# A fused transformer decoder layer on one core: the setup ahead of the first batch in another order

## The chip, the core and the metric

The kernel runs on one core of a Trainium2 chip. The metric is the device time of one execution in microseconds (us). The engines are named as in the profile: PE is TensorE's matmul side and PEld its weight loads, DVE is VectorE, ACT is ScalarE, POOL is GpSimd, SP is the sync engine that issues most of the transfers. A letter q behind an engine (SPq, ACTq) marks its instruction queue, where transfers are issued. TensorE's clock has two levels, 1.2 and 2.4 GHz; the profile gives the granted share, 0.50 or 1.00.

## What is computed

A decoder layer over 16 batches of 256 tokens with 256 channels, with a layer norm behind each of its three parts:

```
x = layernorm(x + attn(x))          # 16 heads of 16, causal, rotary factors by head index
x = layernorm(x + xattn(x, ctx))    # 16 heads of 64, causal, ALiBi slopes; K and V from ctx
x = layernorm(x + ffn(x))           # rows quantised to int8, one int8 256x256 matmul
q = query @ Wq + bq;  k = key @ Wk + bk;  v = value @ Wv + bv      # Wq, Wk, Wv: 256x1024
logits = q k^T / sqrt(64) + causal + slope[h] * (i - j)
out = softmax(logits) v @ Wo + bo                                  # Wo: 1024x256
```

## The kernel before

All weights stay in SBUF. A 32-bit weight or activation is split into a high part (a copy in a shorter 32-bit format) and a low part (raw minus high), and a product is three matmuls: high by high, low by high and high by low. The first attention's weights (`w1`: Q, K and V side by side, 256 columns each) are first rotated by the rotary factors (`rope`, for Q and K), then split.

Every engine runs the same program of "bodies". `body(-1)` makes Q, K and V of batch 0 for the first attention (units `qq`, `kk`, `vv`). `rest_of_setup` follows. Then `body(0)` to `body(17)` each walk through 32 steps. In steps 0 to 15 of body i stand the 16 heads of the first attention of batch i ("kind 1"), in steps 16 to 31 those of the second attention of batch i-1 ("kind 2"). Body 0 has therefore no heads in its second half. Between the heads stand units of projection from the table `UNITS` (step, name, offset of the batch): `q0` to `q3`, `k0` to `k3`, `v0` to `v3` for the second attention, `o1` and `o2` for the output projections, `x1T` for the turned output of the first layer norm. A unit takes one of two PSUM banks, `proj_bank0` and `proj_bank1`, in turn; PE fills it (`proj_full`), ACT or DVE takes it (`proj_taken`). All engines run their own list strictly in order and wait on semaphores.

Q and K of the first attention take a detour: ACT copies them with their bias into `qk1`, then three bf16 parts of each are made (ACT the high one, POOL subtracts it in `high_less`, ACT copies the middle one, POOL subtracts again in `middle_less`). SP stores the parts in DRAM (`store_parts`, L459) and loads them back as "stacks" `q_st` and `k_st`, twelve loads of 128 KB (`load_stack`, L471). A body's first scores (L1106) wait for all twelve.

A group of heads ends with this way: sums inverted and turned on DVE (L885), stored and spread by SP (L437, L450), `y1T` on DVE, `o1` on PE (L1012), layer norm on DVE and POOL, `x1T` on PE (L989), its split on ACT and DVE, then `q0` of the next body.

`rest_of_setup` waits for the last of 22 loads (`loaded_rest`), then ACT makes the high parts of Wk, Wv, Wo and Wq, and DVE first scales Wq by head (16 instructions, L761) and then makes the four low parts (L768 to L775), and adds the biases that PE has multiplied by the weights (L972).

Of the kernel before, what the change touches and what calls it, by code (L numbers as in the profile page):

```python
# [57 lines left out]
EARLY = ("k2", "v2", "k3", "v3")  # L58
EARLY_STEP = 26
MIDDLE_STEPS = (14, 16)  # L60
O2_STEPS = (6, 7, 8, 9)
# [94 lines left out]
def units_of(i):  # L156

    units = [(step, what, n % 2) for n, (step, what, off) in enumerate(UNITS)
             if there(i + off) and not (isinstance(i, int) and i + off == 0 and what in EARLY)]
    if isinstance(i, int) and i == 0:  # L160
        units += [(EARLY_STEP, what, (n + 1) % 2) for n, what in enumerate(EARLY)]
        units.sort(key=lambda u: u[0])
    return units
# [11 lines left out]
def bank_use(i, what, back=0):  # L175

    if isinstance(i, int):
        body = i - back
        return uses_before(0 if body == 1 and what in EARLY else body, what)

    bank, first = uses_before(LOOP_FROM - back, what)
    per_body = sum(u[2] == bank for u in units_of(LOOP_FROM))
    assert uses_before(LOOP_FROM + 1 - back, what) == (bank, first + per_body)
    return bank, per_body * i + (first - per_body * LOOP_FROM)
# [14 lines left out]
def build(nc, x, xT_in, cT_in, w_attn, bqk, bqk_swapped, bv1, w_proj, b_proj, wq, bq, wk, bk, wv, bv, wo, bo,  # L199
# [11 lines left out]
    with ExitStack() as stack:  # L211
# [37 lines left out]
        rel_mask = sb("rel_mask", [P, T])  # L249
        minus_round = sb("minus_round", [P, 1])  # L250
# [70 lines left out]
        loaded_first = sem("loaded_first")  # L321
        tables_loaded = sem("tables_loaded")
        loaded_rest = sem("loaded_rest")
# [45 lines left out]
        FIRST_LOADS, TABLE_LOADS, REST_LOADS = 5, 2, 22  # L369

        ROTATED = 2
        LOW_PARTS = ROTATED + 2
        FIRST_SETUP = LOW_PARTS + 3
        SCALED = FIRST_SETUP + H + 1
        SETUP = SCALED + 2 + 4 + 2
# [249 lines left out]
        def _(act):  # L627
# [74 lines left out]
            def body(i):  # L702
                for t in range(STEPS):
# [11 lines left out]
                    for what in units_at(i, t):  # L715
                        unit(i, what)
# [528 lines left out]
```

## Time and profile before

| | |
|---|---|
| three runs | 1088.02, 1088.62, 1090.86 us, median 1088.62 |
| the profiled execution | 1084.99 us, of which 1083.2 us are the span of the trace |
| granted TensorE clock, mean | 0.982 |
| busy share of the span | PE 92%, PEld 77%, DVE 77%, ACT 66%, POOL 34% |
| first scores of body 0, of body 1 | 42.64 us, 88.38 us |
| a body in the steady part | 61.9 us |

The table is read with the program's order in mind: a body in the middle of the run is full of PE work, and the two stretches ahead of the first scores of body 0 and of body 1 are not.

### The profile page before, as it was taken

The page shows a single profiled execution, that of the slowest core. Times are in us where ns is not written, and L with a number is a line of the kernel's source. Part 1 is how long each engine was busy: PE and PEld are TensorE (multiplying, and loading weights), DVE is VectorE, ACT ScalarE, POOL GpSimd, SP SyncE. Part 2 cuts the span into 40 slices and gives each one's busy share as a digit, 9 for nine tenths or more (in the row PEclk, how much of TensorE's full clock was granted, in tenths as well). Part 3 has the DMA queues.
Part 4 walks back from the last instruction along what each step waited for, and adds up shares of the span by engine and source line. Part 5 has one row for each costly group of instructions (what it writes and reads, how often), then busy time and mean ns, then how long its engine had stood idle before and what let it go on. Part 6 is the DMA issues. An engine that isn't in the chain of part 4 may idle for free.

```text
span 1083.2 us, 27275 instructions
## 1 busy us (share of the span) xinstructions
PE 993.2 (92%) x8728; PEld 828.8 (77%) x8728; DVE 833.2 (77%) x3347; ACT 718.0 (66%) x2624; POOL 364.3 (34%) x408
## 2 busy tenths in 40 slices
PE   2578999999999999999999999999999999999883
PEld 2367688887878788887978888797878878787752
DVE  2845777979788787978788787978878787889583
ACT  3647667676766777676776867676677767676360
POOL 2140424333342333433242433334233333222322
PEclk9789999999999999999999999999999999999996
DMA  8533332505152341505133250514234150511010
GB/s 281 104 75 54 84 87 60 120 16 127 41 118 63 80 101 42 112 29 130 51 86 95 60 121 13 129 41 110 71 80 101 38 112 23 130 31 42 21 43 19
DMA packets 66477, 85.03 MB, mean 79 GB/s; under 512 B 21024, under 2 KB 51872, under 8 KB 63264
## 3 DMA queue, kind: packets, MB, share of 16 engines
q1 hardware_dynamic: 65904, 83.29, 32.1%
q8 instruction: 71, 1.16, 0.5%
q14 instruction: 70, 0.57, 0.2%
q10 hardware_dynamic: 432, 0.01, 0.0%
HBM read 65.17 MB, written 18.09 MB: 77 GB/s over the span
## 4 chain that ended last, share of the span: by engine, by line
PE 73%; DVE 9%; DMA 5%; issue 5%; POOL 3%; ACT 2%; SPq 2%; DVEq 0%; POOLq 0%
PE proj_bank L997 20%; PE probsT_bank L1124 13%; PE out_bank L1156 12%; PE score_bank L1113 8%; PE proj_bank L1005 8%; PE proj_bank L1087 6%; DVE masked L862 3%; PE score_bank L1106 3%; PE proj_bank L1012 3%; DMA k_st<-parts_dram 2%; DVE probsT L901 2%; POOL y2T_l L553 2%; SPq L471 1%; DVE recip L895 1%; DMA recip_dram<-recip_t 1%
## 5 line engine op out<-in xcount | busy, mean ns | idle before, releaser
L709 ACT ACTIVATE probs<-masked,neg_max 128x128 f32<-128x128 f32 (+1 forms) x1024 | 456.4, 448 | 242.3 <-DVE neg_max L862 238.8
L901 DVE COPY probsT<-probsT_bank 128x384 f32<-128x384 f32 x512 | 260.0, 549 | 59.6 <-PE probsT_bank L1124 59.3
L1124 PE MATMUL probsT_bank<-ident,probs 128*128 128x128 f32 x1536 | 217.5, 277 | 5.5 <-ACT probs L709 3.9
L1124 PEld LDWEIGHTS probsT_bank<-ident,probs 128*128 128x128 f32 x1536 | 172.0, 141 | 31.0 <-issue 15.4
L709 ACT ACTIVATION_READ_ACCUMULATOR probs<-masked,neg_max 128x1 f32 x1024 | 194.5, 190 | 0.0
L862 DVE CUSTOM_DVE_ANT_0 masked<-score_bank,mask 128x128 f32<-128x128 f32 (+1 forms) x512 | 152.3, 353 | 48.4 <-PE score_bank L1106 44.9
L862 DVE CUSTOM_DVE_ANT_0 masked<-score_bank,rel_mask 128x128 f32<-128x128 f32 (+1 forms) x512 | 152.3, 352 | 45.8 <-PE score_bank L1113 42.5
L1156 PE MATMUL out_bank<-probsT,v 128*32 128x256 f32 (+3 forms) x2048 | 146.9, 334 | 17.9 <-DVE probsT L901 17.9
L1156 PEld LDWEIGHTS out_bank<-probsT,v 128*32 128x32 f32 (+1 forms) x2048 | 92.5, 124 | 75.7 <-DVE probsT L901 26.1
L1113 PE MATMUL score_bank<-k,q 64*128 64x128 f32 (+1 forms) x1024 | 118.5, 350 | 2.1 <-DVE neg_max L862 2.0
L551 POOL CAST y2T_h<-recip 128x512 fp32r<-128x512 f32 x64 | 39.9, 623 | 197.0 <-DVE recip L895 197.0
L527 POOL TENSOR_SCALAR ln_v<-ln_mv 128x2 f32<-128x2 f32 x48 | 10.5, 219 | 260.4 <-DVE ln_mv L794 260.4
L1113 PEld LDWEIGHTS score_bank<-k,q 64*128 64x128 f32 x1024 | 67.1, 186 | 28.6 <-issue 19.3
L1087 PE MATMUL proj_bank<-wo_h,y2T_h 128*128 128x256 f32 x256 | 79.1, 309 | 8.7 <-POOL y2T_l L553 8.7
L862 DVE DVE_READ_ACCUMULATOR2_ANT neg_max<- 128x1 f32 x1024 | 84.3, 82 | 0.1
L553 POOL TENSOR_TENSOR y2T_l<-recip,y2T_h 128x512 fp32r<-128x512 f32 x64 | 82.0, 1281 | 5.1
L997 PE MATMUL proj_bank<-cT_h,wk_h 128*128 128x256 f32 x256 | 77.9, 304 | 1.1 <-ACT q L693 1.1
L1106 PE MATMUL score_bank<-k_st,q_st 96*128 96x128 bf16 (+1 forms) x512 | 65.2, 250 | 14.5 <-DMA k_st<-parts_dram 11.8
L997 PE MATMUL proj_bank<-x1T_h,wq_h 128*128 128x256 f32 x256 | 77.5, 303 | 0.9 <-ACT q L693 0.9
L1087 PE MATMUL proj_bank<-wo_l,y2T_h 128*128 128x256 f32 x256 | 72.5, 283 | 0.0
L1087 PE MATMUL proj_bank<-wo_h,y2T_l 128*128 128x256 f32 x256 | 72.4, 283 | 0.0
L997 PE MATMUL proj_bank<-cT_l,wk_h 128*128 128x256 f32 x256 | 72.1, 282 | 0.0
(119 smaller groups left out, 2137.1 us busy)
## 6 DMA issues: line engine op xcount, KB each, us to landing
recip<-recip_dram SPq DMA_DIRECT2D x128, 128.0 KB, 2.9
parts_dram<-parts SPq DMA_DIRECT2D x32, 384.0 KB, 3.2
q_st<-parts_dram SPq DMA_DIRECT2D x96, 128.0 KB, 4.3
k_st<-parts_dram SPq DMA_DIRECT2D x96, 128.0 KB, 4.5
xT_raw<-in_xT SPq DMA_DIRECT2D x16, 256.0 KB, 3.5
x_in<-in_x SPq DMA_DIRECT2D x16, 256.0 KB, 3.5
cT_raw<-in_cT SPq DMA_DIRECT2D x16, 256.0 KB, 4.0
recip<-recip_dram SPq DMA_DIRECT2D x128, 32.0 KB, 1.9
```

The source lines that it names most:

```text
L551: nc.gpsimd.tensor_copy(y2T_hl[0][:, p:p + 2], y).then_inc(y2_split, 1)
L553: nc.gpsimd.tensor_tensor(y2T_hl[1][:, p:p + 2], y, y2T_hl[0][:, p:p + 2].bitcast(f32), ALU.subtract).then_inc(y2_split, 1)
L709: done = nc.scalar.activation(probs[:, t % HEAD_SLOTS, lo:hi], masked[:, t % 2, lo:hi], ACT.Exp, bias=neg_max[:, t % 2, q:q + 1], scale=-1 ...
L862: done = nc.vector.tensor_tensor_reduce(out=masked[:, t % 2, lo:hi], in0=score_bank[t % 2][:, lo:hi], in1=(mask1 if kind == 1 else rel_mas ...
L901: nc.vector.tensor_copy(probsT[:, copy_slot(t)], probsT_bank[t % 2][:, 0:SC]).then_inc(turned_copied, 1)
L997: done = nc.tensor.matmul(pb[:, n * T:(n + 1) * T], w_hl[w][:, k, col:col + P], src_hl[s][:, k], start=(m == 0), stop=(m == len(steps) - 1))
L1005: done = nc.tensor.matmul(out_ap, src_hl[s][:, k, q * P:(q + 1) * P], w_hl[w][:, k, lo:hi], start=(m == 0), stop=(m == len(steps) - 1))
L1087: done = nc.tensor.matmul(proj_bank[bank_n][:, q * C:(q + 1) * C], y2T_hl[s][:, k, q * P:(q + 1) * P], wo_hl[w][:, k], start=(half == 0 an ...
L1106: done = nc.tensor.matmul(score_bank[e][:, lo:hi], q_st[:, h + e, q * P:(q + 1) * P], k_st[:, h + e, 0:hi - lo], start=True, stop=True)
L1113: done = nc.tensor.matmul(score_bank[e][:, lo:hi], q2[r:r + D2, h // 2, q * P:(q + 1) * P], k2[r:r + D2, h // 2, 0:hi - lo], start=True, s ...
L1124: done = nc.tensor.transpose(probsT_bank[t % 2][:, c * P:(c + 1) * P], probs[:, t % HEAD_SLOTS, c * P:(c + 1) * P], ident[:])
L1156: done = nc.tensor.matmul(ob[r:r + m, col + lo:col + T], v, probsT[:, copy_slot(t + g - h), plo:phi], start=opens and kt == 0, stop=closes ...
```

## The change

- **Loads.** `w1` comes in three loads (Q's third first), `rope` goes from SP's queue to the head of ACT's. The context `cT_raw` of batch 0, `wk` and `wv` come early. Wq, the eight pieces of Wo and seven smaller tensors are issued by `late_loads`, which SP runs between body -1 and body 0, behind the twelve stack loads. Each group has its own semaphore.
- **Splits.** DVE no longer scales Wq; ACT multiplies by `q_scale` where it copies Q out of PSUM (`scale=q_scale[:, p:p + 1]`, a second per-partition operand beside the bias, in each of the 128 such copies). The splits of Wq and Wo (high and low) are POOL's, in `split_weights`, at 512 to 2048 elements a partition an instruction. POOL also splits the context of batch 0 at once.
- **Parts of batch 0.** DVE makes what POOL made (`first_parts`); `middle` on ACT stands ahead of `kk`.
- **Units.** `k0`, `k1`, `v0`, `v1` of batch 0 (`FIRST`) run ahead of the first scores; `k2`, `v2`, `k3`, `v3` (`EARLY`) at steps 17 to 21 of body 0 instead of step 26. The banks alternate in bodies -1 and 0 too.
- **Bias of Wo.** The eight matmuls of `bv` by the raw Wo and what follows stand at step 22 of body 0 (`end_of_setup`), ahead of `o1`.
- **Table.** ACT runs one small exponential on `warm` at the start, so its table is loaded there.

```diff
-EARLY = ("k2", "v2", "k3", "v3")
-EARLY_STEP = 26
+EARLY = {"k2": 17, "v2": 18, "k3": 20, "v3": 21}
+FIRST = ("k0", "k1", "v0", "v1")
+END_STEP = 22
...
+            load_w1(0)
+            sp.dma_start(xT_raw[:], tiles(xT_in[0])).then_inc(xT_loaded, 16)
+            load_w1(1)
+            load_w1(2)
+            sp.dma_start(cT_raw[:], tiles(cT_in[0])).then_inc(cT_loaded, 16)
             sp.dma_start(ident[:], ident_in).then_inc(ident_loaded, 16)
...
+            def late_loads():
+
+                sp.dma_start(wq_raw, tiles(wq)).then_inc(wq_loaded, 16)
+                for dst, src in (
                     *((raw, wo[k * P:(k + 1) * P]) for k, raw in enumerate(wo_raw)),
...
+            split(cT_hl, cT_raw, cT_loaded, cT_split, 0)
...
+            def split_weights():
+
+                pool.wait_ge(setup_dve, BIAS_ADDED)
+                residual(0)
+                pool.wait_ge(wq_loaded, 16)
+                nc.gpsimd.tensor_copy(wq_hl[0][:], wq_raw).then_inc(weights_split, 1)
+                pool.wait_ge(weights_split, 1)
+                nc.gpsimd.tensor_tensor(wq_hl[1][:], wq_raw, wq_hl[0][:].bitcast(f32), ALU.subtract
+                                        ).then_inc(weights_split, 1)
+                pool.wait_ge(loaded_late, 16 * LATE_LOADS)
+                for n, raw in enumerate((x1, x2, ln_t[0], ln_t[1])):
...
+            act.wait_ge(setup_pool, 1)
+            nc.scalar.activation(warm[:], minus_half[:], ACT.Exp)
...
+                        if what[0] == "q":
+                            done = nc.scalar.activation(q2[:, p], of, ACT.Identity, bias=bq_c[:, p:p + 1],
+                                                        scale=q_scale[:, p:p + 1])
...
+            rotate(0, 0)
+            rotate(0, 1)
+            rotated_sum(0)
+            dve.wait_ge(w1_loaded[1], 16)
+            rotate(1, 0)
+            low_part(0)
+            rotate(1, 1)
+            rotated_sum(1)
+            low_part(1)
+            low_part(2)
...
-                for h in range(H):
-                    of_head = wq_raw[:, :, h * D2:(h + 1) * D2]
-                    nc.vector.tensor_scalar(of_head, of_head, float(q_scales[h]), None, ALU.mult).then_inc(setup_dve, 1)
...
+                pe.wait_ge(setup_dve, K_LOW)
+                for what in FIRST:
+                    if what == "v0":
+                        pe.wait_ge(setup_dve, V_LOW)
+                    unit(-1, what)
```

On DVE, at the end of the setup, there stood before (each row is an instruction: line, operation, output<-inputs; `wk_l` is the low part of Wk, `k2`, `v2`, `q2`, `x1`, `x2` and `ln_t` hold raw weights during the setup):

```order
L763 CAST ident_b<-ident 128x128
L764 CAST probs<-wf_w 128x512
L768 TENSOR_TENSOR wk_l<-k2,wk_h 128x2048 [waits setup_act]
L768 TENSOR_TENSOR wv_l<-v2,wv_h 128x2048 [waits setup_act]
L771 TENSOR_TENSOR wo_l<-x1,wo_h 128x256 [waits setup_act]
L771 TENSOR_TENSOR wo_l<-x1,wo_h 128x256
L771 TENSOR_TENSOR wo_l<-x2,wo_h 128x256 x2
L771 TENSOR_TENSOR wo_l<-ln_t0,wo_h 128x256 x2
L771 TENSOR_TENSOR wo_l<-ln_t1,wo_h 128x256 x2
L775 TENSOR_TENSOR wq_l<-q2,wq_h 128x2048 [waits setup_dve,setup_act]
L781 TENSOR_TENSOR bp_b<-bp_b,out_bank0 128x256 [waits bias_products]
L781 TENSOR_TENSOR bo_b<-bo_b,out_bank1 128x256
```

On DVE, at the same place, there stands now:

```order
L815 CAST ident_b<-ident 128x128 [waits wf_loaded,ident_loaded]
L816 CAST probs<-wf_w 128x512
L822 TENSOR_TENSOR qk1<-qk1,parts 128x512 [waits proj_taken0]
L824 TENSOR_TENSOR parts<-qk1,parts 128x512 [waits parts_ready]
L822 TENSOR_TENSOR qk1<-qk1,parts 128x512 [waits proj_taken1]
L824 TENSOR_TENSOR parts<-qk1,parts 128x512 [waits parts_ready]
L831 TENSOR_TENSOR wk_l<-k2,wk_h 128x2048 [waits setup_act]
L831 TENSOR_TENSOR wv_l<-v2,wv_h 128x2048 [waits setup_act]
L833 TENSOR_TENSOR bp_b<-bp_b,out_bank0 128x256 [waits bias_products]
```

The low parts of Wo and Wq have left DVE, and the four subtractions for batch 0's parts have come to it.

On POOL, from the split of batch 0's input on, there stood before:

```order
L536 TENSOR_TENSOR xT_l<-xT_raw,xT_h 128x512 [waits xT_split]
L560 TENSOR_TENSOR qk1<-qk1,parts 128x512 [waits proj_taken1]
L567 TENSOR_TENSOR parts<-qk1,parts 128x512 [waits parts_ready]
L560 TENSOR_TENSOR qk1<-qk1,parts 128x512 [waits proj_taken1]
L567 TENSOR_TENSOR parts<-qk1,parts 128x512 [waits parts_ready]
L534 CAST xT_h<-xT_raw 128x512 [waits xT_loaded,proj_full1]
L536 TENSOR_TENSOR xT_l<-xT_raw,xT_h 128x512 [waits xT_split]
L621 TENSOR_TENSOR resid1<-x_in,bp_b 128x512 [waits x_loaded,setup_dve]
```

On POOL, from the same split on, there stands now:

```order
L552 TENSOR_TENSOR xT_l<-xT_raw,xT_h 128x512 [waits xT_split]
L550 CAST cT_h<-cT_raw 128x512 [waits cT_loaded]
L552 TENSOR_TENSOR cT_l<-cT_raw,cT_h 128x512 [waits cT_split]
L550 CAST xT_h<-xT_raw 128x512 [waits xT_loaded,proj_full0]
L552 TENSOR_TENSOR xT_l<-xT_raw,xT_h 128x512 [waits xT_split]
L561 TENSOR_TENSOR resid1<-x_in,bp_b 128x512 [waits x_loaded,setup_dve]
L569 CAST wq_h<-q2 128x2048 [waits wq_loaded]
L571 TENSOR_TENSOR wq_l<-q2,wq_h 128x2048 [waits weights_split]
L576 CAST wo_h<-x1 128x512 [waits loaded_late]
L578 TENSOR_TENSOR wo_l<-x1,wo_h 128x512 [waits weights_split]
```

The context's split stands right behind the input's, and the long splits of Wq and Wo (three more pairs for Wo follow) stand ahead of batch 1's parts in POOL's queue.

On PE, at the end of body 0, there stood before, behind the last of eight K and V units:

```order
L1005 MATMUL proj_bank0<-wv_l,cT_h 128x512
L989 MATMUL proj_bank1<-ident,x1 128x128 [waits ln_steps0,proj_taken1]
L989 MATMUL proj_bank1<-ident,x1 128x128 x3
L1106 MATMUL score_bank0<-k_st,q_st 128x128 [waits stacks_loaded,max_ready]
L1106 MATMUL score_bank0<-k_st,q_st 128x256
```

On PE, at the same place, there stands now, behind `v3`:

```order
L1083 MATMUL proj_bank1<-wv_l,cT_h 128x512
L1059 MATMUL score_bank1<-x1,bv_c 128x256 [waits loaded_late]
L1059 MATMUL score_bank1<-x1,bv_c 128x256
L1059 MATMUL score_bank1<-x2,bv_c 128x256 x2
L1059 MATMUL score_bank1<-ln_t0,bv_c 128x256 x2
L1059 MATMUL score_bank1<-ln_t1,bv_c 128x256 x2
L1090 MATMUL proj_bank0<-wp,y1T 128x256 [waits out_taken,proj_taken0]
L1090 MATMUL proj_bank0<-wp,y1T 128x256 x3
L1067 MATMUL proj_bank1<-ident,x1 128x128 [waits ln_steps0,proj_taken1]
L1067 MATMUL proj_bank1<-ident,x1 128x128 x3
L1186 MATMUL score_bank0<-k_st,q_st 128x128 [waits stacks_loaded,max_ready,setup_dve]
L1186 MATMUL score_bank0<-k_st,q_st 128x256
```

No K or V unit stands between `o1` (the rows with `y1T`) and the first scores of body 1 any longer; four of the eight, and the bias matmuls of Wo, stand ahead of `o1`.

## Rows read from the trace of the kernel before

**Rows 1.** Busy time by stretch, a steady body (columns: PE, PEld, DVE, ACT, POOL, clock, DMA).

```profile
272.00:333.00 61.00, 59.64 (x539) 50.48 (x536) 50.23 (x204) 43.10 (x162) 22.14 (x25) 1.00 0.33 80
```

**Rows 2.** The chain that ended last, in order of time: start, duration, what.

```profile
2.71 6.23 DMA probsT<-in_rope
...
24.18 3.91 DMA parts_dram<-parts
...
33.11 9.40 DMA k_st<-parts_dram
42.64 0.49 PE score_bank L1106 x2
...
78.98 9.27 DMA k_st<-parts_dram
88.38 0.34 PE score_bank L1106 x2
```

**Rows 3.** The timeline of the setup: start, duration, what, idle before it.

```profile
4.57 0.61 POOL L534 CAST xT_h<-xT_raw 128x512 fp32r<-128x512 f32 x1 [2.67 <-DMA xT_raw<-in_xT]
5.26 1.26 POOL L536 TENSOR_TENSOR xT_l<-xT_raw,xT_h 128x512 fp32r<-128x512 f32 x1
...
11.68 1.28 ACT L634 ACT_TABLE_LOAD   x1 [11.68 <-DVE probsT L745]
...
13.73 2.06 DVE L751 TENSOR_TENSOR w_l<-probsT,w_h 128x512 fp32r<-128x512 f32 x3
...
14.55 0.55 PE L997 MATMUL proj_bank<-xT_h,w_h 128*128 128x256 f32 x1 [14.55 <-DVE w_l L751]
...
17.49 0.84 ACT L677 ACTIVATE qk<-proj_bank,bqk_r 128x256 f32<-128x256 f32 x2 [2.51 <-PE proj_bank L997]
...
22.99 1.16 POOL L567 TENSOR_TENSOR parts<-qk,parts 128x512 bf16<-128x512 f32 x1 [2.69 <-ACT parts L722]
```

**Rows 4.** The timeline of the setup's second half.

```profile
27.38 3.39 PE L972 MATMUL out_bank<-x,bv_c 128*128 128x256 f32 x8
...
40.85 0.41 DVE L781 TENSOR_TENSOR bo_b<-bo_b,out_bank 128x256 f32<-128x256 f32 x1
```

**Rows 5.** The timeline from body 0's last heads to body 1's second pair of scores.

```profile
59.92 1.17 POOL L560 TENSOR_TENSOR qk<-qk,parts 128x512 f32<-128x512 f32 x1 [17.32 <-ACT parts L677]
...
66.01 2.79 PE L1156 MATMUL out_bank<-probsT,v 128*32 128x256 f32 x32 [0.89 <-DVE probsT L901]
...
73.48 1.99 PE L1012 MATMUL proj_bank<-wp,y1T 128*128 128x256 f32 x8 [1.82 <-DVE y1T L895]
...
78.42 1.71 DVE L800 TENSOR_SCALAR x<-ln_t,ln_mv,ln_r 128x256 f32<-128x256 f32 x2 [1.15 <-POOL ln_r L529]
...
86.66 0.60 PE L989 MATMUL proj_bank<-ident,x 128*128 128x128 f32 x4
...
91.77 0.51 PE L1106 MATMUL score_bank<-k_st,q_st 96*128 96x128 bf16 x4
```

**Rows 6.** Two lines of DVE over the run: durations min/median/max in ns.

```profile
L853 DVE TENSOR_SCALAR y_out<-y_out x16: 385/1486/1487, 174.8 to 1072.3; 128x512 f32<-128x512 f32 x16
L940 DVE TENSOR_TENSOR ln_t<-ln_t,x x16: 686/702/704, 187.4 to 1077.0; 128x512 f32<-128x512 f32 x16
```

**Rows 7.** Two lines of ACT over the run, same columns.

```profile
L693 ACT ACTIVATE q<-proj_bank,bq_c x128: 452/468/482, 90.5 to 1024.7; 128x256 f32<-128x256 f32 x128
L659 ACT COPY v<-proj_bank x32: 364/373/379, 25.8 to 925.2; 128x256 f32<-128x256 f32 x32
```

**Rows 8.** Busy time by stretch, as in rows 1: loads, and TensorE's clock.

```profile
15.00:20.00 5.00, 3.34 (x19) 3.05 (x19) 0.79 (x2) 1.57 (x4) 0.86 (x1) 1.00 1.02 412
38.00:39.00 1.00, 0.00 (x0) 0.00 (x0) 1.00 (x3) 0.00 (x0) 0.00 (x0) 0.50 1.06 131
66.00:68.00 2.00, 1.99 (x24) 1.04 (x28) 0.00 (x0) 0.62 (x1) 1.29 (x2) 0.50 0.08 16
88.00:90.00 2.00, 1.62 (x14) 1.50 (x15) 1.81 (x9) 0.47 (x3) 0.00 (x0) 1.00 0.96 302
```

More of the change, by code:

```diff
@@ L158, in units_of @@
     units = [(step, what, n % 2) for n, (step, what, off) in enumerate(UNITS)
[L159 to L163, printed above, removed]
+             if there(i + off) and not (i + off == 0 and (what in EARLY or what in FIRST))]
+    if i > 0:
+        return units
+    units += [(STEPS, what, 0) for what in FIRST] if i < 0 else [(step, what, 0) for what, step in EARLY.items()]
+    units.sort(key=lambda u: u[0])
+    return [(step, what, (n + i + 1) % 2) for n, (step, what, _) in enumerate(units)]
 def uses_before(i, what):
@@ L175, in bank_use @@
 def bank_use(i, what, back=0):
[L177 to L184, printed above, removed]
+    body = i - back
+    if body == 1 and what in EARLY or body == 0 and what in FIRST:
+        body -= 1
+    return uses_before(body, what)
 def units_at(i, t):
@@ L249, in build @@
         rel_mask = sb("rel_mask", [P, T])
+        warm = sb("warm", [P, QT])
         minus_round = sb("minus_round", [P, 1])
@@ L508, in body @@
                 spread_recip(i, 24)
-            bodies(sp, body)
+            bodies(sp, body, late_loads)
             sp.wait_ge(out_stored, 16 * NB + 16)
@@ L624, in _ @@
-            bodies(pool, body, lambda: pool.wait_ge(loaded_rest, 16 * REST_LOADS))
+                    if there(i) and there(i + 1) and t == 27:
+                        pool.wait_ge(ln_steps[0], LN_VECTOR * i + 1)
+                        residual(i + 1)
+            bodies(pool, body, split_weights)
         @block.scalar
         def _(act):
-            for dst, src in ((rope_col[:], rope_col_in), (bqk_c[:, 0], bqk), (bqk_c[:, 1], bqk_swapped)):
-                act.dma_start(dst, src).then_inc(loaded_first, 16)
@@ L714, in body @@
                         take_integers(i - 2)
+                    if t in MIDDLE_STEPS and not there(i):
+                        middle(0, MIDDLE_STEPS.index(t))
                     for what in units_at(i, t):
                         unit(i, what)
[L717 to L722 removed]
+                    if t in MIDDLE_STEPS and there(i) and there(i + 1):
+                        middle(i + 1, MIDDLE_STEPS.index(t))
             bodies(act, body, rest_of_setup)
@@ L820, in unit @@
                     dve.wait_ge(resid_ready, b + 1)
+                    if what == "o1" and not there(i - 1):
+                        dve.wait_ge(weights_split, WO_SPLIT)
                     nc.vector.tensor_tensor(ln_t[n][:], halves, resid[:], ALU.add).then_inc(taken, 1)
```

241 lines of the change are left out of this document (134 added, 107 removed).

## The prediction, made before the changed kernel ran

> **What bounds the kernel now.** The busy time by stretch comes first: a body in the steady part has 59.64 us of PE work in 61 us [rows 1]. There PE is the bound, and an edit of the setup changes nothing in it. Time can only be won where PE waits, and the chain that ended last shows where: it runs to the first scores of body 0 at 42.64 us and to those of body 1 at 88.38 us through the last `k_st` load, 9.40 us and 9.27 us long, both times [rows 2]. What is worth anything is thus the time at which body 1's first scores start; behind them stands nearly the same PE work as before. The first scores of body 0 have two gates close together: the last `k_st` load lands at 33.11 + 9.40 = 42.51 us, and DVE's setup ends at 40.85 + 0.41 = 41.26 us [rows 2, 4]. Taking the four low parts from DVE alone would give nothing. The stacks have to be early, and they hang on Q's parts: stored from 24.18 us, landed at 28.09 us, and from there the twelve loads take 14.4 us to 42.51 us [rows 2]. Ahead of the parts stand the landing of `rope` at 2.71 + 6.23 = 8.94 us [rows 2], the rotation, the table load (1.28 us from 11.68 us), three low parts from 13.73 us, PE's `qq` from 14.55 us and ACT's copies from 17.49 us [rows 3].
>
> **Until Q's parts are ready (24.15 us before, 22.99 + 1.16 [rows 3]).**
> - Loads. 320 KB had landed at 4.57 us [rows 3], 1600 KB at 8.94 us [rows 2], some 290 KB a us. Now Q's third and `rope` are the first 512 KB, on two queues: 4.57 + 192 / 290 = 5.2 us instead of 8.94 us, which is -3.7 us.
> - Table and order. Before, PE started 14.55 - 8.94 = 5.6 us behind the landing. Now the table load (1.28 us) is off this way, and Q's low part stands right behind the first rotation of K; as the rotations stay as long, I take -1.4 us.
> - Parts. From ACT's start to the finished parts of Q it took 24.15 - 17.49 = 6.66 us [rows 3], since `middle` stood behind `kk` and the subtractions were POOL's at 1.16 us. Now it is ACT's four copies (a pair takes 0.84 us, the four some 1.6 us), twice DVE's 0.69 us (one of the low parts in the row of three takes a third of 2.06 us), ACT's 0.6 us for the middle part, and four hand-overs of some 0.05 us, 3.8 us: -2.9 us.
> - Sum -8.0 us. ACT hands Q's and K's parts on in turn, and K's follow by some 3 us as before, hidden by the issue of the first six stack loads.
> - POOL beside DVE. The splits of `xT` and now also `cT` (twice 0.61 + 1.26 us = 3.7 us [rows 3]) fall into DVE's rotations, which before met none. DVE's one-input operation in SBUF is held for the whole of POOL's: 385 ns alone, 1486 ns beside [rows 6]. The rotations have two SBUF inputs. The only such operation beside POOL in the trace is L940, which starts some 0.15 us before the end of a split and stays at 702 ns against 686 ns [rows 6]: no hold seen, but an overlap too short to rule one out. Bounds 0 and +3.7 us; I take the middle, +1.8 us.
> - The Trainium skill, "SBUF — State Buffer", on the shared port pair, says that GpSimd and a VectorE operation with two SBUF inputs exclude each other for a whole instruction where GpSimd reads SBUF. By that the term would be 3.5 us rather than 1.8 us.
> - The store of Q's parts (3.91 us) at some 18 us meets the tail of the loads: 4.9 MB instead of 7 MB stand ahead of it, and the last stretch of loading moves 412 GB/s [rows 8]; it is through at about 18 us. Bounds 0 and +2 us, taken +0.5 us.
>
> The stacks need their 14.4 us as before; the late loads are issued behind them on the same queue. First scores of body 0: -8.0 + 1.8 + 0.5 = -5.7 us, at some 36.9 us. The other gate is `v1` of batch 0: behind K's parts come ACT's casts and DVE's low parts of Wk and Wv, some 8 us in all, then two V units of 1.45 to 2.9 us each and a copy, by a rough count at 33 to 35 us. It is near, and takes over if the stacks gain more than 2 us beyond this.
>
> **Body 0.** Its heads are bound by ACT and DVE and stay. `kk` no longer waits for `qq`'s bank, and PE comes warm from the K and V units: bounds 0 and -0.6 us, taken -0.4 us. POOL now has Wq's and Wo's splits there: by four times and once the 512-element instructions, (0.61 + 1.26) x 8 = 15 us, plus 2.6 us for Wq's MB to land behind the stacks. It is free 17.6 us after the first scores and is wanted for batch 1's parts 17.3 us after them, as before (59.92 us [rows 5]); ACT asks for the result only 3 us later, so I take 0.
>
> **From body 0's heads to body 1's scores.** Measured from the last heads, the stacks of batch 1 land as before, at 88.25 us on the old scale [rows 2], since SP's list there keeps its order. Beside it runs `o1`. Before, PE did the last P times V at 66.01 us, `vv`, then waited for `y1T` till 73.48 us, and its K and V units came behind [rows 5]. Now P times V, five units and the Wo bias stand ahead of `o1`. A unit takes (91.77 - 88.87) / 2 = 1.45 us (two Q units fill that stretch [rows 5]). Sum on the old scale: 66.0 + 1.5 + 5 x 1.45 - 0.9 (`k2` begins in the gap before) + bias 3.4 to 6.8 (four of its eight matmuls took 3.39 us at half clock [rows 4]) + 2.0 = 79.3 to 82.7 us, plus 3 us if the clock is at 0.50 in the first 6 us as it was at 66 us [rows 8]. From the end of `o1` to `x1` it took 80.13 - 75.47 = 4.66 us, from the turn at 86.66 us to the split 2.0 us [rows 5]. That makes 86.0 to 92.4 us against the stacks' 88.25 us. Bounds 0 and +3.7 us; taken +0.4 us, the middle case ending about level.
>
> **TensorE's clock at body 1.** Before, PE worked up to 87.3 us and met the scores at 1.00 [rows 5, 8]. Now it has only the 0.60 us turn in some 6 us. In the setup, idle behind its bias matmuls, it stood at 0.50 at 38 us [rows 8]. The two Q units then take 5.1 us rather than 2.9 us, ACT waits for the first of them, and the second pair of scores, 3.39 us behind the first before, comes some 2.3 us later. Bounds 0 and +2.9 us, taken +2.3 us.
>
> **The scale operand.** A copy of 128x256 from PSUM takes 373 ns plain and 468 ns with a bias per partition [rows 7]: an operand costs 0.094 us, and 128 copies of Q now have one more, 12.0 us of ACT. PE, at 59.64 of 61 us [rows 1], covers it in the steady bodies, where ACT has 18 us free. Only body 1's first half is bound by ACT. Bounds 0 and +12.0 us, taken +0.5 us.
>
> **Sum:** -5.7 - 0.4 + 0.4 + 2.3 + 0.5 = -2.9 us. The profiled execution of 1084.99 us (a span of 1083.2 us and 1.8 us around it) would become 1082.1 us. It lies 3.6 us below the median of the three runs, 1088.6 us, so the median becomes 1085.7 us, -0.27%. About 0.3%, or 3.3 us, is what a measurement of this kernel can tell from no change, so the forecast stands just inside that line.
>
> **The rivals.**
> 1. DVE is not held by POOL, or the clock at body 1 stays up. Without the hold -4.7 us, 1083.9 us; with both -7.0 us, 1081.6 us. For it: L940's 702 ns. Against it: L853's 1486 ns, and the long gap of PE.
> 2. DVE is held throughout (+3.7 us) and the rest stands: -1.0 us, 1087.6 us, no difference to be measured. The rule of the Trainium skill named above is this case.
> 3. Slower: POOL is late. ACT's `middle` for batch 1 stands ahead of the exponentials of the last head, so once POOL ends its Wo splits more than about 2.5 us behind my figure, each us more moves the last sums, the stacks and everything behind. It decides against the change from 2.5 + 2.9 + 3.3 = 8.7 us on; at 10 us the median would be 1093.2 us. For it: its long queue waits for the last of fifteen late loads. Against it: in the old setup 3 MB of weights went at over 400 GB/s.
> 4. The scale operand shows in each body. Wholly exposed, +11.5 us, 1097.2 us; against it speaks what PE covers [rows 1].
> 5. The gain goes nowhere since the DVE or PE gate of body 0 holds 41 us: 1088.6 us or a little over. Against it: ten us of low parts have left DVE.
>
> **Chances.** The forecast's neighbourhood, -4.5 to -1.5 us, has 0.40; rival 1 0.30; rival 2 0.18; rival 3 0.05, rival 4 0.03, rival 5 0.04. About half of the forecast's share lies beyond 3.3 us, with nearly all of rival 1: faster by over 0.3% 0.48; within 0.3% 0.43 (the other half, rivals 2 and 5); slower by over 0.3% 0.09, from 3 and 4 and a little for what has not been seen. The range takes in both ends of rival 1 and rival 2: 1080.8 to 1089.0 us. As cases of both signs do not share the chance, it needs no second one.
>
> **What the new profile would show.** DVE's first instruction at 5 to 6 us; PE's `qq` at 9.5 to 13.5 us; the rotations at some 0.3 us each, or a few over 1 us where POOL's splits lie (rival 2). Q's parts stored near 18 us; the chain still through `k_st` before both first scores, at 35 to 39 us and 46 us later. A PE clock of 0.50 for some us from body 1's first scores, with the second pair 5 to 6 us behind the first. ACT's Q copies at 560 ns. I am wrong if the first scores of body 0 wait for DVE or PE, if ACT waits for POOL in body 0's last heads, or if body 1's first scores wait for `x1T`.

## The result, and the profile after

| | before | after |
|---|---|---|
| runs | 1088.41 us (1088.02 to 1090.86, 4) | 1072.78 us (1070.60 to 1074.31, 4) |
| ratio | | 0.9846, 95% interval 0.9829 to 0.9862 |
| profiled execution, span | 1084.99 us, 1083.2 us | 1073.42 us, 1071.6 us |
| first scores of body 0, of body 1 | 42.64 us, 88.38 us | 39.70 us, 84.20 us |
| a steady body | 61.95 us | 60.83 us |

The kernel became 15.6 us faster, five times the forecast and outside its range. The last line of the table is the surprise: a body that the forecast called untouched became 1.1 us shorter. The two profiled executions are 11.6 us apart. Up to POOL's second add of the second residual (165.17 us before, 164.50 us after) the changed kernel gains 0.7 us; in the fourteen stretches between this add and the last one it gains 13.2 us; and behind the last one it loses 2.3 us (62.3 us for 60.1 us), for which no cause was looked for.

The setup first. The chain that ended last, in the changed kernel (start, duration, what; it answers to [rows 2]):

```profile
2.15 6.20 DMA bqk_c<-in_bqk_swapped
8.45 1.03 DVE bqk_t L800
...
14.87 2.92 PE proj_bank L1075 x12
17.81 0.84 ACT qk L713 x2
...
24.99 0.37 SPq L476
...
30.55 9.01 DMA k_st<-parts_dram
39.70 0.51 PE score_bank L1186 x4
...
75.15 8.92 DMA k_st<-parts_dram
84.20 0.80 PE score_bank L1186 x4
```

DVE does not start at 5 to 6 us but at 8.45 us, and what it waits for is the smallest load of all, 2 KB of biases that stand behind `rope` on ACT's queue. `rope` itself and Q's third of `w1` had landed long before. Both were issued at 0.72 us; the last number is the time in us from there to the landing:

```profile
probsT<-in_rope ACTq DMA_DIRECT2D x1, 256.0 KB, 4.2
probsT<-in_w_attn SPq DMA_DIRECT2D x1, 256.0 KB, 4.5
```

All five loads count on one semaphore, and DVE waits for the last of them. The timeline of the setup after (start, duration, what, idle before) answers to [rows 3]:

```profile
7.50 0.61 POOL L550 CAST xT_h<-xT_raw 128x512 fp32r<-128x512 f32 x1 [5.59 <-DMA xT_raw<-in_xT]
8.19 1.26 POOL L552 TENSOR_TENSOR xT_l<-xT_raw,xT_h 128x512 fp32r<-128x512 f32 x1
8.45 1.02 DVE L800 TENSOR_TENSOR bqk_t<-bqk_c,rope_col 128x8 f32<-128x8 f32 x1 [8.45 <-DMA bqk_c<-in_bqk_swapped]
...
10.42 1.52 POOL L552 TENSOR_TENSOR cT_l<-cT_raw,cT_h 128x512 fp32r<-128x512 f32 x1
...
10.74 1.55 DVE L782 TENSOR_TENSOR probs<-probsT 128x128 f32<-128x128 f32 x2
...
13.27 0.48 DVE L782 TENSOR_TENSOR probs<-probsT 128x128 f32<-128x128 f32 x2
...
20.79 0.69 DVE L824 TENSOR_TENSOR parts<-qk,parts 128x512 bf16<-128x512 f32 x1 [0.69 <-ACT parts L741]
```

A product of 8 elements takes DVE 1.02 us while POOL's subtraction runs, and a pair of rotations 1.55 us beside the context's split against 0.48 us alone. So DVE with two SBUF inputs is held until POOL's instruction ends, as in rival 2.

At body 1's first scores the busy time by stretch (as [rows 8]) shows the clock at its lower level (0.50), behind a wait in which PE had only the turn to do (the four matmuls of the first row); the second pair starts at 89.47 us, 5.3 us behind the first:

```profile
82.00:84.00 2.00, 1.08 (x4) 0.71 (x4) 0.20 (x1) 0.59 (x1) 1.26 (x1) 0.52 0.73 142
84.20:86.20 2.00, 2.00 (x11) 1.94 (x12) 1.49 (x9) 0.69 (x3) 0.00 (x0) 0.50 0.66 225
86.20:88.20 2.00, 2.00 (x11) 2.00 (x10) 0.00 (x0) 0.89 (x4) 0.00 (x0) 0.50 0.00 0
```

Now the steady part. One body, measured from POOL's add of the second residual to the next such add, in the kernel before (it refines [rows 1], whose window of 61.00 us was shorter than a body):

```profile
413.05:475.00 61.95, 60.58 (x547) 51.11 (x546) 50.74 (x207) 44.07 (x164) 22.73 (x27) 1.00 0.34 79
```

and the same body after:

```profile
408.08:468.91 60.83, 60.44 (x547) 50.98 (x546) 50.01 (x207) 44.36 (x164) 22.75 (x26) 1.00 0.35 81
```

PE has as many matmuls and nearly the same work in 1.12 us less. What PE waited for over the whole run before (us in total, times, longest):

```profile
PE out_bank L1156 <- DVE probsT L901: 17.9, 22, 1.0
```

and after:

```profile
PE out_bank L1236 <- DVE probsT L963: 3.3, 7, 0.7
```

That wait sits at one place, once a body. The timeline there, before (`y_out<-y_out` is DVE's quantise, `x<-x,bf_b` POOL's add of the third residual, `probsT` the copy for which P times V waits):

```profile
421.44 1.18 POOL L560 TENSOR_TENSOR qk<-qk,parts 128x512 f32<-128x512 f32 x1
...
422.50 0.21 DVE L885 STREAM_TRANSPOSE recip_t<-recip_h 128x32 f32<-128x32 f32 x1
422.56 1.28 POOL L581 TENSOR_TENSOR x<-x,bf_b 128x512 f32<-128x512 f32 x1
422.63 1.49 DVE L853 TENSOR_SCALAR y_out<-y_out 128x512 f32<-128x512 f32 x1
...
424.05 1.01 DVE L901 COPY probsT<-probsT_bank 128x384 f32<-128x384 f32 x2
425.11 1.51 PE L1156 MATMUL out_bank<-probsT,v 128*32 128x256 f32 x32 [1.05 <-DVE probsT L901]
```

and after:

```profile
416.64 1.17 POOL L600 TENSOR_TENSOR qk<-qk,parts 128x512 f32<-128x512 f32 x1
...
417.59 0.50 DVE L915 TENSOR_SCALAR y_out<-y_out 128x512 f32<-128x512 f32 x1
417.77 1.46 POOL L621 TENSOR_TENSOR x<-x,bf_b 128x512 f32<-128x512 f32 x1
418.02 1.01 DVE L963 COPY probsT<-probsT_bank 128x384 f32<-128x384 f32 x2
419.08 1.51 PE L1236 MATMUL out_bank<-probsT,v 128*32 128x256 f32 x32
```

Before, POOL's add begins 0.07 us ahead of the quantise and DVE is held until about its end: 1.49 us. After, the quantise begins 0.18 us ahead, takes 0.50 us, and POOL's add is the one that is held, 1.46 us for 1.28. Both instructions wait for the same earlier step of DVE (the division, L847), which is done 2 us before, so that wait orders nothing. POOL comes to its add straight from `high_less` (idle 0), DVE to the quantise straight from the transpose; their order is a tie that hundredths decide. The held one costs PE 1.0 us where it is DVE's, and nothing where it is POOL's.

This is what the Trainium skill, "SBUF — State Buffer", section "SBUF: two separate sides", says of the shared port pair: where a VectorE instruction in a 2-port perf mode or with two SBUF inputs meets one of GpSimd, whichever starts first has it for the whole instruction, and the other waits. The trace agrees in both directions, with 1.49 us for the held quantise and 1.46 us for the held add.

The changed program has in its steady bodies the same instructions in the same order on PE, DVE, POOL and SP. Two things differ there: the scale operand on ACT, and the 8 byte tile `warm`, which lies in the middle of the list of tiles and moves every tile behind it by 32 bytes. A third could be the phase that the new setup hands on. The experiments separate the three.

### The profile page after: what moved, and what is told of

It is laid out like the page before. It is cut to its first block, busy times and chain, and to the rows that moved or that the text cites. A ratio compares the mean times of both kernels' runs of the same rounds, so it can differ in the third digit from the quotient of the medians.

```text
span 1071.6 us, 27259 instructions
## 1 busy us (share of the span) xinstructions
PE 997.4 (93%) x8728; PEld 833.7 (78%) x8728; DVE 819.6 (76%) x3326; ACT 721.8 (67%) x2620; POOL 374.7 (35%) x414
## 4 chain that ended last, share of the span: by engine, by line
PE 70%; DVE 11%; DMA 7%; issue 4%; POOL 3%; ACT 2%; SPq 2%; ACTq 0%; DVEq 0%; POOLq 0%
PE proj_bank L1075 19%; PE probsT_bank L1204 12%; PE out_bank L1236 11%; PE score_bank L1193 7%; PE proj_bank L1083 7%; PE proj_bank L1167 6%; DVE masked L924 4%; PE score_bank L1186 3%; DMA k_st<-parts_dram 3%; PE proj_bank L1090 3%; DVE probsT L963 3%; DMA recip_dram<-recip_t 2%; POOL y2T_l L593 2%; SPq L488 2%; DVE recip L957 1%
## 5 line engine op out<-in xcount | busy, mean ns | idle before, releaser
L755 ACT ACTIVATION_READ_ACCUMULATOR probs<-masked,neg_max 128x1 f32 x1024 | 198.7, 194 | 0.0
L543 POOL TENSOR_SCALAR ln_v<-ln_mv 128x2 f32<-128x2 f32 x48 | 10.6, 221 | 266.6 <-DVE ln_mv L854 266.6
L732 ACT ACTIVATE q<-proj_bank,bq_c,q_scale 128x256 f32<-128x256 f32 x128 | 64.9, 558 | 25.7 <-PE proj_bank L1075 25.3
L1075 PE MATMUL proj_bank<-cT_h,wk_l 128*128 128x256 f32 x256 | 73.7, 288 | 0.0
```

Of the source, the lines that this page charges most:

```text
L732: done = nc.scalar.activation(q2[:, p], of, ACT.Identity, bias=bq_c[:, p:p + 1], scale=q_scale[:, p:p + 1])
L755: done = nc.scalar.activation(probs[:, t % HEAD_SLOTS, lo:hi], masked[:, t % 2, lo:hi], ACT.Exp, bias=neg_max[:, t % 2, q:q + 1], scale=-1 ...
L1075: done = nc.tensor.matmul(pb[:, n * T:(n + 1) * T], w_hl[w][:, k, col:col + P], src_hl[s][:, k], start=(m == 0), stop=(m == len(steps) - 1))
```

## The experiments

Times are medians, ratios are against the kernel before on the same chip. "Quantise" is its median duration, "DVE to POOL" its start less that of POOL's add in a typical body, "body" the median distance between adds of the second residual over twelve bodies.

| run | us | ratio (95%) | quantise | DVE to POOL | body |
|---|---|---|---|---|---|
| before | 1087 to 1090 | | 1486 ns | +0.07 us | 61.98 us |
| after | 1072.8 | 0.9846 (0.9829 to 0.9862) | 495 ns | -0.18 us | 60.88 us |
| b_scale_all | 1079.3 | 0.9907 (0.9887 to 0.9927) | 432 ns | -0.11 us | 60.96 us |
| b_scale_q01 | 1087.6 | 1.0000 (0.9985 to 1.0016) | 1484 ns | +0.06 us | 61.97 us |
| b_scale_q3 | 1077.2 | 0.9895 (0.9876 to 0.9914) | 432 ns | -0.11 us | 60.96 us |
| b_resid_late | 1077.2 | 0.9892 (0.9872 to 0.9912) | 384 ns | -0.47 us | 60.89 us |
| a_noscale | 1072.8 | 0.9838 (0.9814 to 0.9862) | 384 ns | +0.01 us | 60.75 us |
| a_resid_late | 1072.6 | 0.9837 (0.9809 to 0.9865) | 490 ns | -0.57 us | 60.83 us |
| a_resid_last | 1071.5 | 0.9829 (0.9805 to 0.9852) | 490 ns | -2.51 us | 60.87 us |
| a_setup | 1070.5 | 0.9818 (0.9796 to 0.9841) | 490 ns | -0.17 us | 60.85 us |
| b_shift | 1073.2 | 0.9871 (0.9854 to 0.9887) | 384 ns | +0.03 us | 60.75 us |
| a_noshift | 1074.4 | 0.9881 (0.9865 to 0.9898) | 431 ns | -0.11 us | 60.94 us |
| a_setup_only | 1084.1 | 0.9976 (0.9962 to 0.9989) | 1486 ns | +0.06 us | 61.97 us |
| a_best | 1072.2 | 0.9865 (0.9847 to 0.9883) | 446 ns | -2.46 us | 60.84 us |
| b_shift_late | 1073.3 | 0.9866 (0.9853 to 0.9880) | 384 ns | -0.46 us | 60.72 us |
| b_shift_x | 1073.6 | 0.9866 (0.9846 to 0.9887) | 385 ns | +0.03 us | 60.75 us |
| b_shift_q | 1087.8 | 1.0004 (0.9992 to 1.0015) | 1480 ns | +0.07 us | 61.94 us |
| a_setup_late | 1071.4 | 0.9848 (0.9831 to 0.9865) | 495 ns | -0.57 us | 60.89 us |

### Is it the order of the two instructions?

`b_resid_late`, one number in the kernel before:

```diff
-                            pool.wait_ge(xq_steps, 4 * b + 2)
+                            pool.wait_ge(xq_steps, 4 * b + 3)
```

> The kernel before with one number changed: POOL's resid add waits for the quantise itself (step 3 of four) and not for the instruction ahead of it. No scale operand, same setup. Theory A: quantise takes 0.39 us with nothing beside it, POOL's add and the middle_less behind it come about 0.3 us later, PE's wait for probsT is gone: a body of about 60.8 us, 1072 to 1075 us. If instead the longer quantise was not what PE waited for, or POOL's delay costs as much at the K parts: 1086 to 1089 us.

`b_scale_all`, `b_scale_q01` and `b_scale_q3` put the operand on all, on the first two or on the last of the four Q units (the condition reads `what in (...)`; scaled weights stay for the others):

```diff
+                        scaled = {"scale": q_scale[:, p:p + 1]} if what in ("q3",) else {}
                         done = nc.scalar.activation(dst[:, p], pb[:, n * T:(n + 1) * T], ACT.Identity,
-                                                    bias=bias[:, p:p + 1])
+                                                    bias=bias[:, p:p + 1], **scaled)
```

> The kernel before, with the setup untouched, but the 128 Q copies on ACT carry the scale operand (the weights are multiplied by 1.0 in its place, by the same 16 instructions). Theory A (who gets to SBUF first): in the steady bodies of the kernel before, POOL's resid add starts 0.08 us ahead of DVE's quantise and DVE's takes 1.49 us in place of 0.39; the longer Q copies (558 ns for 467) make ACT's middle cast and so POOL 0.25 us later, DVE starts first and PE's wait of 1.0 us a body goes. It expects quantise at about 0.5 us, POOL's add at about 1.45, a body of 60.8 to 61.5 us, and 1088.4 - 14 x 1.1 = 1073 to 1076 us. Rival B (the gain is set by the setup: another phase of transfers, or the addresses in SBUF that the new tile shifted): no change to the bodies, 1088.4 to 1090 us.

> The kernel before with the scale operand on q0 and q1 alone (steps 0 and 1; heads 8 to 15 keep scaled weights). Theory A: ACT waits for PE several times between step 1 and the middle cast behind step 14, so these copies' 0.18 us a unit are used up there and POOL is not later; quantise stays at 1.49 us, 1088 to 1089 us. A rival C, by which any slower copy of Q (ACT's share of the whole, or the sharing of PSUM) is enough: half the gain or all of it, 1074 to 1081 us.

> The kernel before with the scale operand on q3 alone (step 13, the last copies ahead of the middle cast). Theory A: 0.18 us later on ACT against a lead of POOL of 0.08 us, so the order of the two flips already with a quarter of the operands: quantise about 0.4 to 0.6 us, the whole gain, 1073 to 1076 us. Rival C: a quarter of it, about 1084 to 1085 us. Rival B: 1088.4.

The explicit wait alone gives 10.8 us. The timeline of `b_resid_late` at the place shows it:

```profile
423.76 0.39 DVE L853 TENSOR_SCALAR y_out<-y_out 128x512 f32<-128x512 f32 x1
424.06 1.01 DVE L901 COPY probsT<-probsT_bank 128x384 f32<-128x384 f32 x2
424.23 1.28 POOL L581 TENSOR_TENSOR x<-x,bf_b 128x512 f32<-128x512 f32 x1 [0.48 <-DVE y_out L853]
```

The operand works by its place and not by its amount: on q0 and q1 it changes nothing, on q3 alone it gives as much as on all. Rival C, a share of the gain by the share of the operands, is out.

In the three runs that turn the order (b_resid_late, b_scale_all, b_scale_q3) the quantise and the body came about as expected, but the times, expected at 1072 to 1076 us, were missed by 1 to 4 us. The median body does shorten by 1.0 to 1.1 us, which over the thirteen bodies with the held quantise makes 14 us. Those thirteen bodies together shorten by 10.6 us in b_resid_late, by 11.1 in b_scale_all and by 10.8 in b_scale_q3, since some of them take 61.1 to 63.0 us; in the longest, PE waits 2.0 us for `k_st`. PE's total wait for `k_st` in b_resid_late (17.5 us, before 11.8 us) says less than it seems to: 13.9 us of it stand ahead of the first scores of body 0, at 45.25 us, before anything that the edit touches. Over the nine profiles with the old setup these first scores lie anywhere from 42.3 to 45.3 us, and the profile of the kernel before, at 42.64 us, is one of the early ones.

### Is the scale operand what did it in the changed kernel?

`a_noscale` takes `scale=q_scale[:, p:p + 1]` out of the changed kernel, and leaves out the factor of the scores by head with it.

> The changed kernel with ACT's Q copies as before (no scale operand; Wq stays unscaled, so the factor of the scores by head is left out of the computation). Everything else of the change is in it: this is the setup's part alone. Theory A: POOL is first again at the quantise, 1.49 us there, bodies of 61.9 us, and what is left of the gain is the setup's: by the difference between the changed kernel (1072.8) and the kernel before with the order repaired (1077.2), 4.4 us, so 1083 to 1085 us. Rival B (the setup's phase or the shifted addresses free the quantise): 1073 us. My sum of before the result without its scale term: 1085.0.

This refuted my first theory. The time is that of the changed kernel, and the quantise still takes 384 ns. DVE starts it at 9.52 us behind the add of the second residual where the kernel before has 9.59 us, and POOL stands at 9.51 us in both: something else made DVE 0.07 us earlier.

### Setup or addresses?

`b_shift` is the kernel before with one unused tile, `a_noshift` the changed kernel with `warm` at the end of the list, `a_setup_only` that without the operand too:

```diff
+        pad = sb("pad", [P, QT])
         minus_round = sb("minus_round", [P, 1])
```

> The kernel before with one unused tile of 8 bytes a partition ahead of minus_round, where the changed kernel has `warm`: all tiles behind it (inputs, stacks, x1T, cT, q, k, v, probs, probsT) lie 32 bytes further, as in the changed kernel, so most of PE's operands begin at a multiple of 64 bytes and probsT no longer does. Nothing else differs. Theory D (addresses): PE's matmuls take a few hundredths of a microsecond less in this stretch, DVE's quantise comes at 9.52 us behind the anchor in place of 9.59, level with POOL (9.51), and takes 0.4 us as in the run without the scale operand; bodies of 60.8 us, 1073 to 1077 us. If the setup's phase does it (theory B as it stands): bodies of 61.95, 1088 to 1090.

> The changed kernel with `warm` allocated last, so that every other tile lies where it lay before. The scale operand stays. Theories A and D together: the scale operand alone makes POOL 0.18 us late, so DVE is still first; PE's own 0.1 us a body comes back: bodies of 60.95 us and 1.5 us more in all, 1074 to 1075 us. Theory B: 1072.8.

> The changed kernel without the scale operand (the factor by head is left out of the scores) and with `warm` allocated last: both steady effects of the change are out, only the reordered setup is left. Theories A and D: POOL first, quantise 1.49 us, bodies of 61.95 us; the setup's own gain is what is left, 3 to 5 us by the 80.21 to 82.00 and 165.17 to 164.50 of the two profiles (0.7) and by the loads' spread: 1084 to 1087 us. Theory B: 1072.8 again.

An unused tile makes the kernel before 14.1 us faster. The timeline of `b_shift` shows how close it is:

```profile
421.98 1.53 POOL L582 TENSOR_TENSOR x<-x,bf_b 128x512 f32<-128x512 f32 x1
422.00 0.38 DVE L854 TENSOR_SCALAR y_out<-y_out 128x512 f32<-128x512 f32 x1
```

The recorded starts are even the other way round by 0.02 us, and yet it is POOL's add that is held: POOL's previous subtraction (420.85 + 1.17 = 422.02 us) was only ending when the quantise began. `a_noshift` shows that the operand alone is enough too (1074.4 us, quantise 431 ns): each of the two edits turns the order by itself, and only without both, in `a_setup_only`, is it the old one.

The setup alone is worth 3.2 us (1084.1 against 1087.3; by the interval 1.2 to 4.1 us). One of its bodies is an experiment of its own: there POOL came late, DVE was first, and the quantise took 0.54 us,

```profile
360.88 0.54 DVE L914 TENSOR_SCALAR y_out<-y_out 128x512 f32<-128x512 f32 x1
361.09 1.46 POOL L621 TENSOR_TENSOR x<-x,bf_b 128x512 f32<-128x512 f32 x1
```

and the body took 61.02 us, while the next ones are back at 1.49 and at 61.94 us.

### Which tiles, and how much without the tie?

`b_shift_x` adds a second such tile ahead of `q2`, so that only the tiles from `x_in` to `cT_l` change their place against multiples of 64 bytes; `b_shift_q` has that second tile alone; `b_shift_late` is the first shift with the explicit wait.

> The kernel before with x_in to cT_l (batch inputs, their splits, the stacks, v1, y1T, x1, x1T) shifted by 32 bytes, and everything from q2 on by 64, so that only the first group changes its place against multiples of 64 bytes. Between DVE's anchor and the quantise PE runs products of x1T, xT and cT and scores from the stacks, all in this group: quantise at 9.52 to 9.55 us, first or level with POOL, 0.4 us long, 1073 to 1077 us. If it needs the other group: quantise at 9.59, 1.49 us long, 1087.

> The kernel before with only q2 and what lies behind it (k2, v2, y2T, x, y_out, masked, probs, probsT) shifted by 32 bytes. By the same theory PE is not earlier ahead of the quantise: 9.58 to 9.59 us, 1.49 us long, bodies of 61.9 us, 1086 to 1088 us. If the group of the probabilities carries it: 1073 to 1077.

> The kernel before with both: the 32 byte shift, and POOL's resid add waiting for the quantise. Against the run with the explicit wait alone (1077.2, bodies of 60.9) this shows what the addresses are worth with the order out of play; against the shift alone (1073.2), what the order written down adds. If the shift is order plus 0.1 to 0.2 us of PE time a body: 1073 to 1075, bodies of 60.75. If the shift were only another way to the same order: 1077.

The group with `xT`, `cT`, `x1T` and the stacks carries it all. From the scores ahead of the add of the second residual to the first scores of the second attention PE takes 7.77 to 7.78 us in the kernels with this group shifted by 32 bytes (b_shift, b_shift_x, after, a_noscale) and 7.82 to 7.83 us in those without (before, b_shift_q, a_noshift). Behind most of these matmuls stands one operand of this group. The two ends of the stretch, in the kernel before:

```profile
412.21 0.51 PE L1106 MATMUL score_bank<-k_st,q_st 96*128 96x128 bf16 x4
...
420.03 0.93 PE L1113 MATMUL score_bank<-k,q 64*128 64x128 f32 x8
```

in `b_shift`:

```profile
411.62 0.50 PE L1107 MATMUL score_bank<-k_st,q_st 96*128 96x128 bf16 x4
...
419.39 0.93 PE L1114 MATMUL score_bank<-k,q 64*128 64x128 f32 x8
```

and in `a_best` (below), where the group lies 160 bytes further than before:

```profile
405.31 0.51 PE L1194 MATMUL score_bank<-k_st,q_st 96*128 96x128 bf16 x4
...
413.13 0.93 PE L1201 MATMUL score_bank<-k,q 64*128 64x128 f32 x8
```

This last one, 7.82 us again, is against the reason that theory D gives. 160 bytes are an odd multiple of 32, so by the remainder at 64 bytes `a_best` lies as `b_shift` does, and it is slow all the same. (Other tiles moved in it too, `ident` among them; the other two edits in it are not the reason, since `a_setup` and `a_resid_last` have 7.77 us.) That the address of a tile changes PE's time is shown; by what rule it does so is open.

With the order fixed by the wait, the shift takes a body from 60.89 to 60.72 us; over thirteen bodies that is 2.2 us of the 3.9 us between 1077.2 and 1073.3. The intervals of these two runs overlap (0.9872 to 0.9912 and 0.9853 to 0.9880), so the bodies show this effect and the whole times do not.

### Versions that might be better

`a_resid_late` adds the explicit wait to the changed kernel, `a_resid_last` puts POOL's add behind `middle_less` of K, `a_setup` changes two orders of the setup, `a_setup_late` is that with the wait, and `a_best` is `a_setup`, `a_resid_last` and every larger tile at a multiple of 64 bytes.

```diff
-            for dst, src in ((rope, rope_in.partition_broadcast(P)), (rope_col[:], rope_col_in), (bqk_c[:, 0], bqk),
-                             (bqk_c[:, 1], bqk_swapped)):
+            for dst, src in ((rope_col[:], rope_col_in), (bqk_c[:, 0], bqk), (bqk_c[:, 1], bqk_swapped),
+                             (rope, rope_in.partition_broadcast(P))):
...
+            pool.wait_ge(setup_dve, LOW_PARTS[2])
             split(cT_hl, cT_raw, cT_loaded, cT_split, 0)
```

> The changed kernel with POOL's resid add waiting for the quantise. Theory A: quantise 0.39 us for 0.50, POOL's add 1.28 for 1.46; PE waited for neither any more, so nothing or 0.1 us a body: 1071.5 to 1073 us. If the two effects were independent of each other: 10 us less, 1062.

> The changed kernel with POOL's resid add behind middle_less of K, so that K's last part is stored 1.3 to 1.4 us earlier. In the changed kernel some bodies (4 or 5 of 15) are 61.4 us long and PE waits 0.5 us there for k_st; by theory A these are what is left once DVE is early: they go, 0.5 x 5 = 2.5 us less, 1070 to 1071 us. If k_st is late for another reason (the transfers themselves): 1072 to 1073 us.

> The changed kernel with the three small loads ahead of rope on ACT's queue, and POOL's split of the context behind DVE's low parts. In the changed kernel DVE starts at 8.45 us, 1.0 us of it after the other loads are there, and loses 0.5 (first product 1.02) and about 0.7 us (pair beside the context's split 1.55 for 0.9) to POOL. If DVE's work is the path to the first scores: these 1.3 to 2 us come back there, half of it at the end: 1071 to 1072 us. If the stack loads take it up (k_st is what the first scores wait for): 1072 to 1073.5 us.

> The changed kernel with the small loads first and the context's split later (1070.5 by itself), and POOL's resid add waiting for the quantise. The order is right already, so nothing or 0.5 us less: 1070 to 1071 us, quantise 0.38 to 0.49 us in every body.

> The changed kernel with three things together: the small loads first and the context's split later (1070.5 by itself), POOL's resid add behind middle_less of K (1071.5 by itself), and every tile of 64 bytes or more at a multiple of 64 bytes. If they add up: 1072.8 - 2.3 - 1.3 = 1069.2 us, and by theory D up to 1 us less from the copied probabilities and the masks, which lie at odd multiples of 32 bytes in the changed kernel: 1067.5 to 1069.5. If alignment does nothing: 1069 to 1070; if DVE's phase against POOL is lost by it: 1075 or more.

In `a_resid_late` and `a_setup_late` the time came about as expected, and in `a_resid_late` the quantise did not: it takes 490 ns where 390 were expected, although POOL's add begins 0.57 us behind it. What it meets is POOL's previous subtraction, which ends at 415.99 + 1.17 = 417.16 us:

```profile
415.99 1.17 POOL L600 TENSOR_TENSOR qk<-qk,parts 128x512 f32<-128x512 f32 x1
416.95 0.49 DVE L915 TENSOR_SCALAR y_out<-y_out 128x512 f32<-128x512 f32 x1
```

The 0.50 us of the changed kernel are this too (417.59 us against 416.64 + 1.17 = 417.81 us), and in a_resid_last, without the add anywhere near, it is 490 ns as well.

All five lie between 1070.5 and 1072.6 us and their intervals overlap that of the changed kernel: no version beats it by more than can be told. The 10 us of the order are had once. In `a_setup` the collisions only moved; its timeline:

```profile
8.95 0.17 DVE L801 TENSOR_TENSOR bqk_t<-bqk_c,rope_col 128x8 f32<-128x8 f32 x1 [8.95 <-DMA probsT<-in_rope]
...
17.35 1.28 POOL L552 TENSOR_TENSOR cT_l<-cT_raw,cT_h 128x512 fp32r<-128x512 f32 x1
17.57 1.61 DVE L823 TENSOR_TENSOR qk<-qk,parts 128x512 f32<-128x512 f32 x1 [0.77 <-ACT parts L714]
```

The first product is at 0.17 us again and the rotations run free, but a subtraction of the parts is held instead, and DVE still starts at 8.95 us: behind the small loads `rope` takes 6.7 us from its issue where it took 4.2 us at the head of the queue. The first scores of body 0 come at 38.68 us. `a_best` was expected at 1067.5 to 1070 and missed it: some of its bodies are 61.4 to 61.8 us long, and PE waits 8.9 us in total for `k_st`, where the changed kernel waits 5.8 us.

## Why the prediction was wrong

**The step that failed** is this sentence on the bodies of the steady part: "There PE is the bound, and an edit of the setup changes nothing in it." PE was busy for 98% of a body, and the missing 1.4 us were not looked at. Most of them was one wait of 1.0 us, shown above, and the row that explains it was on the table: the quantise at 385 ns at best and 1486 ns in the median [rows 6]. I read it as a price for the setup and did not ask what it does in each of the bodies in which it was measured, nor what sets its order against POOL. The premise that nothing but the scale operand differs there was wrong too: a new tile moved the addresses.

**The scale operand** was given bounds of 0 and +12.0 us. Its size was right, 558 ns a copy for 560 forecast. Its effect had the other sign in the kernel before (b_scale_all: -8.7 us), as a delay of ACT put POOL behind DVE. In the changed kernel the addresses do that already, and the operand is worth nothing that can be measured (a_noscale 1072.8 against 1072.8). My bounds left out a gain though no reason excluded it.

**The setup's sum** was -2.9 us with 0.5 for the operand, and the setup alone gave -3.2 us. That the two agree is partly luck, as the terms missed in both directions:

- Loads, -3.7 us: `rope` and Q's third were to be there at 5.2 us, and they were, at 0.72 + 4.2 and 0.72 + 4.5 us. The term failed by what it left out: DVE's first instruction reads three small loads, two of the biases and `rope_col`, which now stood behind `rope` and were put at nothing. The last landed at 2.15 + 6.20 = 8.35 us, for 8.94 us before, so the term was -0.6 us.
- Table and order, -1.4 us, with POOL beside DVE, +1.8 us: from the last landing to PE's start it took 14.87 - 8.35 = 6.5 us, before 5.6 us, so +0.9 us against a forecast of +0.4 us. The hold is complete wherever two instructions meet, as rival 2 has it, but only three met ahead of PE's start: 1.02, 0.90 and 1.55 us where the same rows of `a_setup` have 0.17, 0.48 and 0.48 us, 2.3 us together where the prediction has 3.5 us at one place and 3.7 us at another for a full hold.
- Parts, -2.9 us, sized right: from ACT's start at 17.81 us to the parts at 20.79 + 0.69 = 21.48 us it is 3.7 us, forecast 3.8 us.
- First scores of body 0: -2.9 us, forecast -5.7 us, the difference being the loads. The median of the nine profiles with the old setup is 43.4 us, and of the six with the new one and none of the two edits of `a_setup` 39.7 us, so -3.7 us is the better figure.
- To body 1's scores: 44.5 us after the first ones, forecast 46 us. The stacks stayed the last gate, and `x1T` was ready with them (84.49 us against 84.07 us), close to level as forecast. By the same medians body 1's first scores came some 6 us sooner (84.2 us for 90.2 us), where the single pair has 4.2 us. Of these 6 us some 2.3 us are lost again behind the last add of the second residual (62.4 us for 60.1 us), a stretch that the forecast did not look at.
- TensorE's clock: 0.50 at body 1's first scores, the second pair 5.3 us behind the first where it had been 3.4 us: +1.9 us, forecast +2.3 us.

**The rivals.** Rival 1 (no hold, or the clock stays up) is refuted by the 1.02 and 1.55 us and by the clock of 0.50, rival 3 by POOL, which was free 0.66 us before ACT handed it batch 1's parts, rival 4 by a_noscale, rival 5 by first scores at 39.70 us that wait for `k_st`. Rival 2 had the hold right, but looked for it in the setup alone. None of the five had the mechanism that made the time.

## What to carry to other kernels

An engine at 98% in a body of 62 us leaves 1.4 us to ask about, and over thirteen bodies it is worth more than what this setup gave: read the waits of one steady body before calling a stretch closed. Where one instruction's minimum and median differ fourfold, find what it meets, and whether their order is written down or is a tie; a tie can be flipped by an edit that has nothing to do with it, here by an operand or by an unused tile. When DVE waits for several loads, give a time to each of them, the smallest too. Make such an order explicit with a wait, so that the next edit is measured for itself.

## What the runs showed of the hardware

- DVE's operations in SBUF with one or with two inputs and POOL's two-input operation exclude each other, and the later one is held until 0.1 to 0.2 us before the recorded end of the other: 384 ns become 1486 ns, 1.28 us become 1.46 to 1.53 us. In this pair DVE was held where POOL led by 0.06 us or more, and POOL where it led by 0.04 us or less.
- Another address in the partition for the group of tiles from `x_in` to `cT_l` is worth 0.05 us in 7.8 us of PE work: 7.77 us with a shift of 32 bytes (b_shift), 7.82 us without (before) and with one of 160 bytes (a_best). The first shift is worth 0.17 us in a body. The rule behind it, and which kind of operand (moving or stationary) carries it, were not separated.
- A load of 2 KB issued behind one of 256 KB on the same queue took 6.20 us, where the 256 KB, issued 1.43 us sooner, took 4.2 us. Issued ahead of them it took 3.3 us.
